# Empty places of the gathered expert tiles read a row of their own, in place of one row for all

## The edit

Two things change. A new constant table `own_row` gives place p of tile n the row (128n + p) modulo 4096, less 2048. Where the sum of a place is zero, that value is added, so that an empty place gathers this row instead of row 2048. Since a zero must now mean "empty" in rank1 too, rank1 uses the coding of rank2, in which tokens from 2048 on are coded one higher, and takes the one away again (`beyond`). The half-precision table loses the 32 columns of the old coding, and the single-precision table gains 80 columns.

```diff
+    c["own_row"] = (P * np.arange(2 * PAIRS)[None] + p[:, None]) % TOKENS - ID_SHIFT
...
     return np.concatenate([-1.0 * (p[:, None] >= p[None]), np.tile(np.repeat(p, SIDE), (P, 1)),
-                           token - ID_SHIFT, token - ID_SHIFT + (token >= ID_SHIFT)], axis=1).astype(np.float16)
+                           token - ID_SHIFT + (token >= ID_SHIFT)], axis=1).astype(np.float16)
...
-        token = core.const16[:, P + P * SIDE + (TILES if capacity else 0):][:, 0:TILES]
+        token = core.const16[:, P + P * SIDE:][:, 0:TILES]
...
             if capacity is None:
-                nc.vector.tensor_scalar(core.gather_id[:, 0:tiles], token_ps[:, 0:tiles], float(ID_SHIFT), None, ALU.add)
+                link(nc.vector.tensor_scalar(beyond[:], token_ps[:, 0:tiles], 0.0, -1.0, ALU.is_gt, ALU.mult))
+                link(nc.vector.scalar_tensor_tensor(second[:], token_ps[:, 0:tiles], 0.0, core.c("own_row"), ALU.is_equal, ALU.mult))
+                link(nc.vector.tensor_tensor(beyond[:], beyond[:], second[:], ALU.add))
+                nc.vector.scalar_tensor_tensor(core.gather_id[:, 0:tiles], token_ps[:, 0:tiles], float(ID_SHIFT), beyond[:], ALU.add, ALU.add)
             else:
...
-                link(nc.vector.tensor_scalar(beyond[:], taken[:], 0.0, -1.0, ALU.is_gt, ALU.mult))
+                nc.vector.tensor_scalar(beyond[:], taken[:], 0.0, -1.0, ALU.is_gt, ALU.mult)
+                link(nc.vector.scalar_tensor_tensor(own[:], taken[:], 0.0, core.c("own_row")[:, 0:tiles], ALU.is_equal, ALU.mult))
                 link(nc.vector.scalar_tensor_tensor(target[:], taken[:], float(ID_SHIFT), beyond[:], ALU.add, ALU.add))
-                nc.vector.tensor_copy(core.gather_id[:, 0:tiles], target[:])
+                nc.vector.tensor_tensor(core.gather_id[:, 0:tiles], target[:], own[:], ALU.add)
```

More of the change, by code:

```diff
@@ L74 @@
     expert_base=MOE_EXPERTS, empty_row=MOE_TILES,
-    lead=FFN_EXPERTS, expert_row=FFN_EXPERTS, restart9=FFN_EXPERTS * GROUPS, codes=2 * TILES, spare_row=2 * PAIRS, headmask=D, headcol=HEADS, cos=SEQ_TILES * DK, sin=SEQ_TILES * DK,
+    lead=FFN_EXPERTS, expert_row=FFN_EXPERTS, restart9=FFN_EXPERTS * GROUPS, codes=2 * TILES, spare_row=2 * PAIRS, own_row=2 * PAIRS, headmask=D, headcol=HEADS, cos=SEQ_TILES * DK, sin=SEQ_TILES * DK,
 )
@@ L603, in rank @@
         hi16, lo16 = (s.sb(n, [P, choices], F16) for n in ("hi16", "lo16"))
-        second, taken, beyond, target = (s.sb(n, [P, tiles]) for n in ("second", "taken", "beyond", "target"))
+        second, taken, beyond, target, own = (s.sb(n, [P, tiles]) for n in ("second", "taken", "beyond", "target", "own"))
         sides = HOT // SIDE
@@ L2069, in allocate @@
     core.bias3 = sb("bias3", [3, BIAS_COLS], BF16)
-    core.const16 = sb("const16", [P, P + P * SIDE + 2 * TILES], F16)
+    core.const16 = sb("const16", [P, P + P * SIDE + TILES], F16)
     core.zero = sb("zero", [P, D])
```

## The program it belongs to

```python
x = x + 0.5 * _L0_ffn_ref(_layernorm(x), ...)     # first expert FFN: 16 experts, each token goes to its best 2
x = x + _L0_attn_ref(_layernorm(x), ...)[0]       # attention, then a mixture: 8 experts, best 2, a capacity each
x = x + 0.5 * _L0_ffn_ref(_layernorm(x), ...)     # second expert FFN, with the same weights as the first
```

```python
CAPACITY = int(CAPF * (N / E))                     # 640 places for each of the 8 experts
idx = jnp.nonzero(mask, size=CAPACITY, fill_value=n * TOPK)[0]
valid = idx < n * TOPK
gate = jnp.where(valid, topk_probs[tok, choice], 0.0)
```

## Where the time went without the edit

| | us |
|---|---|
| median of 3 runs | 759.0 (756.72 to 761.53) |
| the profiled execution, its own time | 754.67 |
| its span in the trace | 752.9 |
| TensorE busy in the span | 528.1 |
| GpSimd busy | 418.4 |
| VectorE busy | 384.0 |
| ScalarE busy | 284.7 |

### One profiled run, no edit

The page is one execution under the profiler, slowest core; times in us unless marked ns, Lnnn a source line. Parts: engine busy times, 40 slices in busy tenths (PEclk is TensorE's granted clock), DMA queues, the critical chain, the costliest instruction groups (busy, mean ns, idle before and its releaser), DMA issues. The chain is left out here.

```text
span 752.9 us, 10786 instructions
## 1 busy us (share of the span) xinstructions
PE 528.1 (70%) x2860; PEld 399.9 (53%) x2860; DVE 384.0 (51%) x1188; ACT 284.7 (38%) x713; POOL 418.4 (56%) x444
## 2 busy tenths in 40 slices
PE   3988989975156889986149989714666649999800
PEld 3834877864035677865127777613333237888600
DVE  5872444432237899746822212148775325555418
ACT  5654344432024666743022424212535314444400
POOL 5414777750777785101067777415777707777730
PEclk9999999997557999986559989955787859999955
DMA  7261455582111121044011132062111323333238
GB/s 217 72 185 32 114 158 143 143 133 60 40 47 47 35 64 37 14 141 128 13 39 46 56 50 54 32 175 73 61 50 43 98 58 96 105 105 104 81 105 258
DMA packets 88518, 66.07 MB, mean 88 GB/s; under 512 B 10151, under 2 KB 80940, under 8 KB 88461
## 3 DMA queue, kind: packets, MB, share of 16 engines
q1 hardware_dynamic: 75596, 40.81, 19.3%
q0 software_dynamic: 11712, 24.04, 12.7%
q10 hardware_dynamic: 1152, 0.53, 0.2%
HBM read 36.59 MB, written 28.75 MB: 87 GB/s over the span
## 5 line engine op out<-in xcount | busy, mean ns | idle before, releaser
L1888 POOL DMA_INDIRECT ffn_pairs<-ffn_out,ffn_target x79 | 77.4, 979 | 44.7 <-issue 22.1
L787 POOL DMA_INDIRECT ffn_rows<-norm_rows,core_gather_id x79 | 78.2, 990 | 38.3 <-issue 21.3
L298 POOL DMA_INDIRECT attn_back<-ffn_out_rows,core_back_slot x64 | 65.1, 1017 | 40.9 <-POOLq L177 22.5
L1641 POOL DMA_INDIRECT expert_rows<-front_norm,front_slot_int x64 | 62.1, 970 | 24.7 <-issue 18.4
L882 DVE TENSOR_TENSOR ffn_hid<-ffn_gate,ffn_gu_ps 128x256 f32<-128x256 f32 (+1 forms) x40 | 16.7, 418 | 76.1 <-ACT ffn_gate L863 76.1
L1531 ACT ACTIVATE moe_hid<-moe_hid_ps,core_b 128x320 f32<-128x320 f32 x64 | 33.5, 527 | 54.2 <-PE moe_hid_ps L1504 53.6
L816 PE MATMUL ffn_gu_ps<-core_gate_up,ffn_rows_t 128*128 x158 | 46.1, 416 | 10.0 <-issue 6.9
L1460 POOL DMA_INDIRECT moe_rows<-moe_rows,core_gather_id x40 | 38.4, 960 | 24.8 <-SPq L1437 12.9
L1916 PE MATMUL ffn_gu_ps<-core_gate_up,ffn_rows_t 128*128 x158 | 45.2, 410 | 8.1 <-issue 6.3
L1470 POOL DMA_INDIRECT moe_pairs<-moe_out,core_scatter_id x40 | 39.4, 984 | 20.2 <-issue 11.3
L1516 PE MATMUL moe_out_ps<-core_moe_w,moe_hid 128*128 128x128 f32 x320 | 49.2, 300 | 0.0
(11 more groups left out here) (271 smaller groups left out, 1350.6 us busy)
## 6 DMA issues: line engine op xcount, KB each, us to landing
ffn_rows<-expert_rows SPq DMA_DIRECT2D x79, 64.5 KB
ffn_out_rows<-ffn_out SPq DMA_DIRECT2D x39, 128.0 KB, 2.2
core_moe_w<-in_w SPq DMA_DIRECT2D x8, 512.0 KB
moe_pairs<-core_zero SPq DMA_DIRECT2D x4, 1024.0 KB, 5.7
front_pair<-moe_pairs SPq DMA_DIRECT2D x8, 512.0 KB, 4.8
last_pair<-ffn_pairs SPq DMA_DIRECT2D x8, 512.0 KB, 6.0
core_x<-in_x SPq DMA_DIRECT2D x8, 256.0 KB, 5.0
norm_rows<-front_norm SPq DMA_DIRECT2D x8, 256.0 KB, 2.2
```

The costliest lines, as they stand in the source:

```text
L298: pool.indirect_dma_start(out=self.got[j % self.depth][:, k, b, :], out_offset=None, in_=self.rows, in_offset=bass.IndirectOffsetOnAxis(ap ...
L787: pool.indirect_dma_start(out=rows[i % ring][:, h, :], out_offset=None, in_=core.norm_rows, in_offset=bass.IndirectOffsetOnAxis(ap=core.ga ...
L1641: pool.indirect_dma_start(out=core.expert_rows, out_offset=bass.IndirectOffsetOnAxis(ap=slot_int[:, j, g:g + 1], axis=0), in_=norm[j % rin ...
L1888: pool.indirect_dma_start(out=core.ffn_pairs, out_offset=bass.IndirectOffsetOnAxis(ap=target[:, n:n + 1], axis=0), in_=out[q % deep][:, h, ...
```

## Measured

The edit saved 0.7% of the run time.

Over ten runs of each kernel the median went from 756.46 us to 751.22 us, a ratio of 0.993 with a 95% interval of 0.990 to 0.996. So the change gains 0.7 to 1.2%, about 1.0% as the mean of the three; between the means of the runs it is 5.4, 6.7 and 9.3 us, 7.1 in the mean. The forecast was 1.2%, and the first comparison alone lies within 1%.

The account below looks back on a forecast made before the run. TensorE was taken to bound ffn1, delayed at its end by slow empty-tile gathers, and, narrowly, the mixture. The terms -8.0 + 0.75 - 2.1 + 0.1 = -9.25 us, taken from 759.0, gave 749.7 us; range 744 to 756.

Parts of the forecast that it names:

- Part 1: End of ffn1: with distinct rows TensorE no longer waits for the last tiles' gathers; 8.0 us saved.
- The landing: ffn1: gathers of empty tiles with distinct rows land 2.6 us after issue, as the 57 earlier gathers did.
- The bound of nothing: ffn1: lower limit of the saving, nothing gained if the rows are not the cause.
- rival C: ffn1 and rank1: the repeated row is not the cause and the chain is longer; slower, 759.9 us, chance 0.10.
- Part 2: Mixture: expert 5's wait and low clock go, new waits come at experts 6 and 7; 2.1 us saved.
- rival B: Mixture: the clock falls after the new 1.9 us wait, costing 3.1 us; 752.8 us, chance 0.23.
- a sign that it is wrong: The forecast is wrong if the clock falls after a wait of under 2 us, or empty tiles still land late.
- A: Whole kernel: the forecast itself, with 2.1 us saved in the mixture; 749.7 us, chance 0.57.
- Rival D: Mixture: GpSimd's start moves forward, TensorE meets it later, all 5.1 us saved; 746.7 us, chance 0.10.
- Part 3: rank1 and rank2: three more linked instructions add 0.75 us in rank1, an unlinked one 0.1 in rank2.
- a us or two: Later blocks: what they may give or take if the clock rises at other points of them than before.
- the chances of 0.60 and 0.37: Whole time: 0.60 for faster by over 1% (under 751.4 us), 0.37 for within 1%.

Follow-up runs that it names:

- the three: Comparisons of the changed kernel with the kernel before: ratios 0.993, then 0.990 and 0.988 in two later comparisons, each on a chip of its own.
- after: The changed kernel itself, against the kernel before: median 751.22 us, ratio 0.993; its profiled execution took 752.44 us.
- chain_only: Changed kernel, but empty places in both rank1 and rank2 read row 2048 again: median 760.00 us, ratio 1.002 to the kernel before.
- ffn_only: Changed kernel, but the mixture's empty places read row 2048 again (distinct rows in ffn1 alone): median 753.04 us, ratio 0.996 to the kernel before.
- after_delay: Changed kernel plus four unused products on GpSimd at the end of ffn1: 756.58 us, ratio 0.998 to the kernel before.
- after_third: The changed kernel measured a third time, nothing altered, against the kernel before: median 751.22 us, ratio 0.988.
- late_turn: Changed kernel, but TensorE turns the next expert's last two tiles after the first three tiles' output matmuls: 749.03 and 749.81 us.
- the last comparison: The changed kernel's third measurement and one with eight added GpSimd products, against the kernel before (759.23 us, 17 runs): 751.22 and 759.34 us.

## Review

### Why the prediction was right, point by point

**Part 1, ffn1.** Right in mechanism and close in size. Forecast: 8.0 us. In after the last four steps take 8.38 us (170.87 less 162.49) in place of the 9.16 that I had put in at 2.29 each (a step is 2.1 us there), so 8.8 are saved there, and counted from the first gather TensorE is 1.1 us further ahead at the start of them; that makes 9.9. Over profiles it is 8.2: three with one row for all took 114.3 to 117.4 us, 115.6 in the mean; ten with 16 or more rows a tile 105.2 to 108.7, 107.4 in the mean. The landing was put too low: I took 2.6 us from a line that speaks for 14 of the gathers and left a slack of 2.7 us before the turn of tile 75. In the four profiles in which that turn waits (0.2 to 0.8 us) it comes 4.5 to 5.3 us after the issue, so the slack was all but gone. The 9.4 us of the earlier trace rows is tile 78; the gather that TensorE waited for took 10.7. The bound of nothing and rival C (759.9) fell with chain_only, whose only difference is the row. By the rule of the Trainium skill that the prediction named (page "DMA: Bandwidth & Descriptors", section "Anatomy of one DMA") the part would have saved nothing. The runs decide against it here: tile 75 of the same size took 10.7 us with one row for all, 7.1 with a row for each tile and 5.3 or less with distinct rows.

**Part 2, the mixture.** The forecast was made of two new waits, 1.1 us at expert 6 and 1.9 at expert 7; they are 1.32 and 1.62. The turn at which I took the sum comes 85.4 us behind the block's first gather where it came 87.4 behind it (468.05 of the earlier trace rows, less 380.6): 2.0 saved, 2.1 forecast. Then rival B happened in this execution: the clock fell behind a wait of under 2 us, which the prediction had named as a sign that it is wrong. Its price was mis-sized. From 457.67 to 472.14 it is 14.47 us, 3.25 more than 11.22, of which 1.62 is the wait, so the clock costs 1.6, not 3.1. So the block of this execution is only 0.5 us shorter. Over profiles it is more: the eight with distinct rows took 106.9 us in the mean, before, chain_only and ffn_only 110.0, so 3.1 saved. In three of the eight the clock falls: behind 1.62 us in after, 1.49 in after_delay, and 1.29 in after_third, whose timeline has:

```profile
445.81 0.44 PE L1497 MATMUL moe_t_ps<-core_const,moe_rows 128*128 128x128 f32 x2 [1.29 <-DMA moe_rows<-moe_rows,core_gather_id]
...
447.58 2.01 PE L1521 MATMUL moe_out_ps<-core_moe_w,moe_hid 128*128 128x128 f32 x8
```

In the other five it does not fall, behind waits of 1.25 to 1.53 us. The three blocks take 107.9 us in the mean and the five 106.3, nearly the same 1.6 us once more. So B is no rival to A but a part of it, in three executions of eight, and A's own mechanism holds in the other five. Rival D is out: TensorE met GpSimd, as its two waits show; only late_turn, which moves the turn, gets what D hoped for.

**Part 3, the added instructions.** Three steps of 0.27 to 0.28 us make 0.83 in place of 0.75: I took the distance of instructions half as wide. chain_only shows +2.1 ± 2.3 by the whole time, which holds it but is no sharper. In rank2 the way from `rank_beyond` to the last instruction went from 1.10 to 1.23 us, 0.13 for the 0.1 forecast. The first gather of ffn1 came 2.4 us later, not 0.75. The other 1.6 lie in front of the chain: at 43 to 47 us the granted clock of this execution is 0.58, where it was 1.00. Over thirteen profiles with the added instructions the first gather comes at 64.2 to 66.7 us, 65.0 in the mean; the lowest is 1.0 later than the 63.2 of before, 0.2 more than the chain explains.

**The sum.** 9.25 us forecast; 5.2 in the first comparison, 5.6 and 8.0 by the medians of the other two, 5.4, 6.7 and 9.3 by the means. The terms that were forecast hold: -8.2, -3.1, +0.83 and +0.13 from the stages, over profiles, make -10.3. What was left out has the other sign. From the last turned tile of ffn1 to the attention block it takes 9.7 to 9.8 us in every cured kernel without a delay and 9.3 to 9.4 in every other, 0.4 more. The first gather of ffn1 comes 1.8 us later in the mean, 1.0 more than the chain. The attention block is 1.5 longer in the mean. With these it is about -7.4, close to the 7.1 of the means. The 0.4 stands in every profile; the other two are measured against one profile of before and against a spread of 7.6 us, and may be chance. So may a fourth: ffn3 and what is behind it take 143.2 to 144.4 us in all thirteen profiles with the added instructions and 142.3 in the one of before. Whether the added code costs more than its instructions is open; chain_only's +2.1 ± 2.3 allows it. The prediction had allowed "a us or two" for later blocks, and the trace shows 5.2 between two executions: that belonged in the range, and it was too small.

Some of the nearness is luck. The 749.7 was counted from a median of three runs, 759.0; over ten runs the kernel before has 756.46, and the same step from there gives 747.2, 4.0 us under the 751.22 that was measured, where 749.7 lies only 1.5 under it. The first comparison, within 1%, sat at the edge where the chances of 0.60 and 0.37 met.

### What to carry to other kernels

Padding in a gather should never point at one common row: let each empty place read a row of its own, which here cost 1 us of small instructions and made two blocks some 11 us shorter by their stages, for 7 us of the whole time. A high DMA share with a low rate is what gives such a place away, and what is waited for there is at times the last tiles, which hold nothing. And judge a gain of 1% by the stage that it is in, since one profile of each kernel can hide it: untouched blocks moved by several us on their own.

### What the runs showed that was not expected

- A shared row is slow already when only the places of one gather share it: 7.1 us from issue to turn for tile 75, against 5.3 or less with distinct rows. With all gathers in flight on one row it is 10.7. 16 rows for 128 places were enough to cure it (5.1).
- The moments at which the granted clock falls differ between executions of one program, with little done differently: 0.77 and 0.97 over the same 30 us of after and after_third, 190.6 to 198.2 us for the same block. Over the 17 runs of the kernel before in the last comparison the time went from 756.39 us at a mean clock of 0.840 to 763.38 at 0.831.
- Behind waits of 1.25 to 1.62 us in the mixture the lower clock followed in three of eight executions (behind 1.29, 1.49 and 1.62) and cost 1.6 us beside the wait; with the waits gone (late_turn, two executions) it did not fall in the same stretch.
